# Folding only the gate columns, loading the main columns with each batch, and a reordered opening

## The diff under test

The main columns of `lwp` are no longer folded, stored and reloaded. Each step loads the batch's transposed weight (`lwT`, 256 KB) and its gate columns (`lw3_d`, 64 KB) into a new tensor `lwf`, at the start of SP's step; POOL adds the identity, ACT makes the high part, POOL the low part. Steps 0 and 1 fold gate columns alone, with five subjects' weights loaded in advance by SP; step 2 stores the eight gate parts once and then loads its own. Inputs are laid out on the host so that a partition's data is contiguous. The opening gets fourteen matmuls on a cleared buffer, the split of Wq ahead of the mask, fewer bias products, parts of batch 0 in `aT` and `x1T` made by DVE, another order of pieces on PE, and row maxima of step -1 in four banks (SN and ST by turns).

```diff
+        lwf = sb("lwf", [P, NC2, NX])
-        lwn = [yn[:, :, :], y[:, :, :]]
-        lcat = [x3[:, :, :], obb...]
-        lwst = [lwp[:, :, :, :], soft...]
+        lwn = [yn[:, :, :], y[:, :, :], msc, pe3, p3T]
+        lw3 = obb[...].rearrange("p (j c n) -> p j c n", j=SUBJ, c=NC2)
...
@@ stack_k
+            low = x1T if isinstance(b, int) and b == 0 else kp
@@ SP: stack_q
+                if isinstance(b, int) and b == 1:
+                    sp.wait_ge(sem("sn_ready"), 1 + UNITS // 2 * half)
+                low = aT if isinstance(b, int) and b == 0 else qp
...
+            def fold_load(j):
+                if j >= NLN:
+                    sp.wait_ge(fold, j - NLN + 1)
+                sp.dma_start(lwn[j % NLN], lw[j]).then_inc(ld_ln[j % NLN], 16)
...
+                def linear_load(su):
+                    sp.wait_ge(sem("lwlo"), done(t - 3))
+                    sp.dma_start(lwf[:, :, 0:D], lwT[su]).then_inc(sem("ld_lw"), 16)
+                    sp.dma_start(lwf[:, :, D:NX], lw3_d[su]).then_inc(sem("ld_lw"), 16)
@@ SP: step -2, after stack_q(1, 0, 0)
-                    sp.wait_ge(btabd, 1)
-                    sp.dma_start(lbs_d, btab).then_inc(lbsaved, 16)
+                    for j in range(NLN):
+                        fold_load(j)
@@ SP: start of a step
+                if isinstance(t, int) and t == 2:
+                    sp.wait_ge(cat, SUBJ)
+                    sp.dma_start(lw3_d..., lw3...).then_inc(lw3saved, 16)
+                if on["F"] and not (isinstance(t, int) and t == 2):
+                    su = which(1, t - 2, SUBJ - 1)
+                    linear_load(su)
                 if on["B"] and not (isinstance(t, int) and t == -1):
                     stack_q(1, t + 1, odd)
@@ SP: after the loads of xsin, adw and xr
                 if on["F"]:
-                    su = which(1, t - 2, SUBJ - 1)
                     if isinstance(t, int) and t == 2:
-                        sp.wait_ge(lsaved[0], 16 * SUBJ // 2)
-                        sp.wait_ge(lsaved[1], 16 * SUBJ // 2)
+                        su = which(1, t - 2, SUBJ - 1)
+                        sp.wait_ge(lw3saved, 16)
+                        sp.wait_ge(btabd, 1)
+                        sp.dma_start(lbs_d, btab).then_inc(lbsaved, 16)
+                        linear_load(su)
                         sp.wait_ge(lbsaved, 16)
-                    sp.wait_ge(sem("lin"), done(t - 3, 2))
-                    sp.dma_start(lwp[:]..., lws_d[su]).then_inc(sem("ld_lw"), 16)
@@ PE: before the bias products
+            pe.wait_ge(sem("hf_set"), 1)
+            for _ in range(14):
+                nc.tensor.matmul(M[2][:, 0:S], hf[:, 0:P], hf[:], start=True, stop=True)
             pe.wait_ge(sem("ld_fixed"), 16)
-            for n, w, col in ((0, "q", 4), (2, "k", 6), (4, "k", 4)):
+            for w, col, n in (("q", 0, 1), ("k", 2, 2)):
@@ PE: scores
+                    opening = isinstance(t, int) and t == -1
+                    rows_to = ST if opening and pair % 2 else SN
-                        pe.wait_ge(sem("maxed"), before(t + 1, 2 * pair))
+                        pe.wait_ge(sem("maxed"), max(0, 2 * pair - 2) if opening else before(t + 1, 2 * pair))
@@ PE: linear
-                    pe.wait_ge(sem("ld_lw"), done(t - 2, 16))
+                    pe.wait_ge(sem("lwhi"), done(t - 2))
+                    pe.wait_ge(sem("lwlo"), done(t - 2))
@@ PE: step -1, after own_keys() and queries()
-                    values("v"); keys_(); output_bias(); scores(0); own_scores(); scores(1); values("vs")
-                    scores(2) ... scores(4); rows_of_maxima(0, t + 1, odd); scores(5) ... scores(7)
+                    scores(0); scores(1); keys_(); scores(2); scores(3); own_scores(); values("v")
+                    scores(4); rows_of_maxima(0, t + 1, odd); scores(5); values("vs")
+                    scores(6); output_bias(); scores(7)
@@ POOL: step -2 no longer splits qf; diagonal(0..3) gone; after att (line 785), before queries_low
+                if on["F"]:
+                    pool.wait_ge(sem("ld_lw"), done(t - 2, 32))
+                    for c in range(NC2):
+                        nc.gpsimd.tensor_tensor(lwf[:, c, c * P:c * P + P], lwf[:, c, c * P:c * P + P], ident[:],
+                                                ALU.add).then_inc(sem("eyed"), 1)
@@ POOL: after tv (line 818), before xb (line 825)
+                if on["F"]:
+                    pool.wait_ge(sem("lwhi"), done(t - 2))
+                    pool.wait_ge(sem("lin"), done(t - 3, 2))
+                    lo(lwp[:, 1], lwf[:], lwp[:, 0]).then_inc(sem("lwlo"), 1)
@@ ACT: step -1: stack_k(1) right after stack_k(0), ahead of queries_out(); fold_high, fold_store, fold_load gone
@@ ACT: after keys_out(), before unit(8)
+                if on["F"]:
+                    act.wait_ge(sem("ld_lw"), done(t - 2, 32))
+                    act.wait_ge(sem("eyed"), done(t - 2, 2))
+                    act.wait_ge(sem("lin"), done(t - 3, 2))
+                    copy(lwp[:, 0], lwf[:]).then_inc(sem("lwhi"), 1)
@@ DVE: opening: memset of hf first, split("q") ahead of the mask; fold_low gone; step -2
-                    split("v")
+                    nc.vector.tensor_copy(aT[0][:], qf[:]).then_inc(sem("qhi"), 1)
+                    nc.vector.tensor_tensor(aT[1][:], qf[:], aT[0][:]..., ALU.subtract).then_inc(sem("qsplit"), 1)
@@ DVE: step -1: split("v"), split("o") ahead of the reductions, the output bias after them
```

More of the change, by code:

```diff
@@ L584, in step @@
                     queries()
+                    pe.wait_ge(sem("ones"), 64)
+                    scores(0)
+                    scores(1)
+                    keys_()
+                    scores(2)
+                    scores(3)
+                    own_scores()
                     free("v")
@@ L730, in step @@
                 odd = 1 - par
-                def diagonal(j):
-                    if not folding(t):
-                        return
-                    j += 4 * t
-                    m = lcat[j % 2]
-                    pool.wait_ge(ld_lc[j % 2], 16 * (j // 2 + 1))
-                    for c in range(NC2):
-                        nc.gpsimd.tensor_tensor(m[:, c, c * P:c * P + P], m[:, c, c * P:c * P + P], ident[:],
-                                                ALU.add).then_inc(eyec, 1)
                 def queries_low():
```

210 lines of the change are left out of this document (74 added, 136 removed).

## The computation

```python
# layer 0: attention, 16 heads of 16, seq1 = x, seq2 = fside; queries and own keys from seq2, other keys and values from seq1
q = (seq2 + b_self) @ Wq + bq
k = concat(seq1 + b_prev, seq2 + b_self) @ Wk + bk
v = concat(seq1, seq2) @ Wv + bv
score_prev = where(key < length[b], q . k_prev / 4, -inf);  score_self = sum(q * k_self) / 4
attn = softmax(concat(score_prev, score_self)) ... ;  x1 = x + attn @ Wo + bo
# layer 1: adapter by language id, then layer norm
y = x1 + relu(x1 @ W1[la] + b1[la]) @ W2[la] + b2[la];  x2 = x1 + norm(y) * gamma[la] + beta[la]
# layer 2: linear by subject id (8 subjects)
x3 = x2 + x2 @ weight[su].T + bias[su]
# layer 3: gate scores from x3, masked by kind, softmax, pooling of x3
s = tanh(x3 @ W1 + b1) . v;  out = x3 + (softmax(mask[kind] + s) @ x3) / count
```

## Where the time went without the edit

| | |
|---|---|
| median of 3 runs | 1001.62 us (999.35 to 1001.9) |
| the profiled execution | 1001.78 us, of which the span of its instructions is 1000.0 us |
| busy share of the span | PE 94%, DVE 69%, ACT 64%, POOL 54% |
| scores(0) of steps 0, 1, 2, 3 | 44.70, 79.51, 118.94, 146.36 us |
| length of a late step | 27.89 us (508.02 to 535.91) |

### Profiler output for the unedited kernel

One profiled execution on the slowest core, in us unless ns is written; L12 is line 12 of the kernel. 1 busy time (PEld: TensorE's weight loads), 2 busy tenths in 40 slices (PEclk: granted clock), 3 DMA queues, 4 the chain that ended last, 5 costly groups with the idle time before them and its releaser, 6 DMA issues. The chain is left out here.

```text
span 1000.0 us, 27758 instructions
## 1 busy us (share of the span) xinstructions
PE 939.9 (94%) x8672; PEld 779.0 (78%) x8672; DVE 689.6 (69%) x1547; ACT 644.9 (64%) x1417; POOL 542.6 (54%) x693
## 2 busy tenths in 40 slices
PE   6678799999999999999999999999999999999864
PEld 6457578888888888888888888888888888887553
DVE  5545367877777777777777777777777777777442
ACT  2245467777766777777766777677776677766631
POOL 4233366656555566665655555665565556554441
PEclk9688799999999999999999999999999999999977
DMA  4446345445444445544544344554454444442320
GB/s 154 133 160 226 130 155 164 155 149 165 140 141 127 136 137 162 163 147 152 163 139 135 128 135 141 162 162 147 152 162 137 131 133 133 148 143 95 103 99 32
DMA packets 120601, 141.85 MB, mean 142 GB/s; under 512 B 10581, under 2 KB 111334, under 8 KB 120550
## 3 DMA queue, kind: packets, MB, share of 16 engines
q1 hardware_dynamic: 113062, 129.91, 40.8%
q10 hardware_dynamic: 7488, 11.30, 3.4%
HBM read 76.63 MB, written 13.68 MB: 90 GB/s over the span
## 5 line engine op out<-in xcount | busy, mean ns | idle before, releaser
L1161 DVE TENSOR_REDUCE mx<-SN 128x2 f32<-128x512 f32 x512 | 329.3, 685 | 99.9 <-PE SN L486 99.9
L901 ACT ACTIVATE pt<-ST 128x512 f32<-128x512 f32 x512 | 276.6, 594 | 99.4 <-PE ST L482 97.7
L482 PE MATMUL ST<-qst,kst 64*128 64x256 f32 x1024 | 189.9, 308 | 7.7 <-DVE mx L1161 4.9
L486 PE MATMUL SN<-kst,qst 63*128 63x256 f32 x1024 | 190.2, 311 | 6.9 <-DVE mx L1161 6.9
L482 PEld LDWEIGHTS ST<-qst,kst 64*128 64x128 f32 x1024 | 137.6, 188 | 56.9 <-issue 27.6
L486 PEld LDWEIGHTS SN<-kst,qst 63*128 63x128 f32 x1024 | 137.3, 191 | 9.0 <-DVE mx L1161 7.0
L463 PE MATMUL PV<-pt,vaug 128*32 128x256 f32 x2048 | 128.1, 392 | 0.0
L726 POOL TENSOR_TENSOR ss<-xsin,ss 128x512 fp32r<-128x512 f32 x32 | 41.2, 1288 | 122.7 <-ACT ss L854 122.1
L463 PEld LDWEIGHTS PV<-pt,vaug 128*32 128x32 f32 x2048 | 61.3, 112 | 47.3 <-ACT pt L901 6.4
L726 POOL TENSOR_TENSOR x2T<-x2f,x2T 128x512 fp32r<-128x512 f32 x32 | 41.1, 1285 | 98.8 <-ACT x2T L854 98.8
L389 PE MATMUL M<-lwp,x2T 128*128 128x320 f32 x384 | 69.2, 316 | 1.0 <-DVE ob L1352 1.0
(11 more groups left out here) (135 smaller groups left out, 2016.3 us busy)
## 6 DMA issues: line engine op xcount, KB each, us to landing
qst<-qp SPq DMA_DIRECT2D x192, 128.0 KB
kst<-kp SPq DMA_DIRECT2D x183, 128.0 KB
lwp<-lws SPq DMA_DIRECT2D x32, 640.0 KB, 6.1
xsin<-in_xsT SPq DMA_DIRECT2D x31, 512.0 KB, 3.4
adw<-in_wad SPq DMA_DIRECT2D x32, 322.5 KB, 3.7
pm<-in_pmask SPq DMA_DIRECT2D x32, 257.0 KB, 2.7
xr<-in_x SPq DMA_DIRECT2D x32, 256.0 KB, 3.9
out<-ob SPq DMA_DIRECT2D x32, 256.0 KB, 2.1
```

Of the source, the lines that this page charges most:

```text
L482: keys = nc.tensor.matmul(ST[e][:, half * S:half * S + S], kst[par][lo_:lo_ + MROW + 1, pair, half * P:half * P + P], qst[par][lo_:lo_ + M ...
L486: rows_ = nc.tensor.matmul(SN[e][:, half * S:half * S + S], qst[odd][hi_:hi_ + MROW, pair, half * P:half * P + P], kst[odd][hi_:hi_ + MROW ...
L901: nc.scalar.activation(pt[:, g, :, j, :], ST[s % 2][:].rearrange("p (h q) -> p h q", h=2), ACT.Exp, scale=SCALE).then_inc(sem("exp_done"), 1)
L1161: nc.vector.tensor_reduce(out=mx[odd][:, :, 8 * (s // 8) + PH * (1 - s % 2) + s // 2 % PH], in_=SN[s % 2][:].rearrange("p (h k) -> p h k", ...
```

## Timing with the edit

The kernel now needs 2.8% less time.

The changed kernel's median is 972.42 us (971.53 to 976.02, 4 runs) beside 1001.43 (999.35 to 1001.90, 4 runs) of the kernel before: a ratio of 0.9721, 95% interval 0.9692 to 0.9750. A second set of runs, beside other kernels, gave 974.06 (970.36 to 977.39) and 0.9728 (0.9705 to 0.9750). The profiled execution took 971.53, its span is 969.7.

A forecast was written before the change was run, and what follows sets the result against it. Late steps were taken as bound by PE's work, the first 119 us by PE's waits and low clock. 1001.8 - 11.7 - 12.3 - 13.4 + 4 + 0 + 2 = 970.4, said as 970; range 964 to 977.

The forecast's parts named there:

- the likeliest case: Whole kernel: the summed terms hold and the time is 970 us, own range 964 to 977; chance 0.55.
- The opening: Up to the first scores of step 0: these come at 33 instead of 44.7, -11.7 us (bounds -14.7 and -6.7).
- The dummies may cost as much as they give: Opening: fourteen idle matmuls end between 5.4 and 8.3 us; queries gain a little from the clock, perhaps offset by their cost.
- Steps 0 and 1: PE's 13.9 us of stalls for folding weights go: step 0 takes 22.5 (-12.3), step 1 takes 26 (-13.4).
- Step 2: Its load lands late and delays POOL, ACT, then PE's sixth pair: +4 us (bounds 0 and +7).
- Late steps: 27 full steps: POOL's and ACT's new work fits their slack, 0 us (between -3 and +8).
- the slack at `pT`: Late steps: 0.96 us between gate exponentials and PE's turn; ACT's 0.74 copy leaves about 0.1 after the handover.
- The slower rival: ACT's new copy and POOL's additions reach PE every step, 1.67 each, 45 us in all: 1015 us; chance 0.06.
- The end: Step 32: ACT waits for POOL's additions after `nv`, gate's exponentials come 1.7 later: +2 us (0 to +4).
- The cold opening: Opening, steps 0 and 1 stay cold and latency-bound: step 0 starts at 37, total 982 us; chance 0.17.
- The 43 us: Added time if `mneg` on DVE waits under POOL's new subtraction in each step and PE with it; not expected.

The follow-up runs named there:

- the repeat: The changed kernel itself, unaltered, run and profiled once more against the kernel before: 974.06 us, ratio 0.9728.
- the early load: Changed kernel with the load of step 2's 256 main columns issued at the head of SP's step: 970.55 us, ratio 0.9691 to the kernel before.
- the filled gaps: Changed kernel with twelve more idle matmuls where PE stood in the opening and step 0: 971.18 us, ratio 0.9705 to the kernel before.

## Review

### Why the prediction was right

970 was forecast with a range of 964 to 977, 972.42 and 974.06 are the two medians, and the mechanisms are those of the likeliest case. Some of the closeness of the single terms is luck, as said with them.

*The opening* (-11.7 forecast, -10.84 measured) has nearly the right sum from parts of which one was mis-sized. The idle matmuls ran until 10.19, not to 5.4 to 8.3. I had taken their price from 12-matmul rows of operands in the rounded format, 0.14 and 0.24 a pass; theirs are plain f32, and a pass took 0.43 us at 1.2 GHz and 0.215 at 2.4. So queries came at 11.72 and not at 9.6, and the first pair at 20.91 and not at 19. The maxima behind it made up for half of this, which is luck: 13.0 us from the first pair to step 0, where I had left 14 for a mix of clocks. In the repeat, where the clock fell, step 0 began at 35.02 and the term was -9.68. "The dummies may cost as much as they give" was right by its test. The four banks are the larger part of this term by their test, 4.1 of waits and 5.2 of clock, and the order of pieces is worth 2.8; these are together more than the term, so they overlap. What DVE's making of the low parts of batch 0 is worth was not tested.

*Steps 0 and 1* (-12.3 and -13.4; -12.78 and -12.34): the stalls for weights went, and what was named as late next, PE itself and the dependence between a pair and its reductions, is what the waits show (2.8 us). These two steps are 25.1 of the 30.3 us. That the stalls and the low clock went is shown by the rows before and after. Which part of the change took them away is not: no run puts back the folding of the main columns, the loading by ACT with two subjects in flight, or the old layout of the inputs.

*Step 2* (+4; +3.84): the chain load, additions, rounding, exponentials, pair 5 came as written, and the early load removed it. Of the 3.84 some 1.1 to 1.8 is the clock behind it, which I had not counted; the slack I had deducted was too small by about that. So the sum is close by luck: the stall alone is 2.0 to 2.7.

*Late steps* (0; +0.73 over 27): the slack at `pT` was there, 0.33 larger than the copy and not 0.1. The slower rival needed 1.2 us a step; doubling the copy gave 0.41.

*The end* (+2; +2.59, and -1.50 in step 30, where the clock fell before and not after, so +1.09 from step 30 on): the exponentials of step 32 behind POOL's additions, as named; moving them gave it back (102.27 and 102.0, and 102.41 before the change).

The cold opening was a rival at 982 for the whole time. It is better seen as something that comes in part in some executions: in the profiled repeat the opening and step 0 took 3.7 us more than in the execution that was profiled first, and the two medians lie 0.9 and 2.5 above that execution.

*The shared ports.* `mneg` has both inputs in SBUF. Its rows with POOL idle, then beside POOL's subtraction into `kp` in step 4 and in step 6 (timelines of DVE and POOL):

```profile
26.42 0.18 DVE L1130 SCALAR_TENSOR_TENSOR mneg<-mx,nself 128x16 fp32r<-128x16 f32 x1
...
155.79 1.29 POOL L754 TENSOR_TENSOR kp<-kf,kp 128x512 fp32r<-128x512 f32 x1
...
156.67 0.44 DVE L1130 SCALAR_TENSOR_TENSOR mneg<-mx,nself 128x16 fp32r<-128x16 f32 x1
...
212.59 1.29 POOL L754 TENSOR_TENSOR kp<-kf,kp 128x512 fp32r<-128x512 f32 x1
...
212.64 1.27 DVE L1130 SCALAR_TENSOR_TENSOR mneg<-mx,nself 128x16 fp32r<-128x16 f32 x1
```

In 58 of its 64 instances it lies beside a POOL instruction that reads SBUF, and in each of them it ends 0.03 to 0.04 us behind one. The six with POOL idle took 0.16 to 0.18 us, the 58 took 0.50 on average and up to 1.27. So the mean of 0.44 in the earlier trace rows, which the prediction takes as the length of `mneg`, is for the most part a wait. DVE loses 58 x 0.32 = 18.6 us to it in the whole execution, but 17.0 before the change too (59 instances, 0.46 on average), and no wait of PE in the changed kernel's profile is for `mneg`. By the rule of the Trainium skill, "SBUF — State Buffer", section "Who interferes with whom", that I had weighed (two SBUF inputs on DVE and a read of GpSimd shut each other out) it should be so where they meet, and the trace agrees. The 43 us that it could have cost did not come: no `mneg` met the new subtraction of 640 columns, and what it waits for the others stays within DVE's slack.

### What to carry to other kernels

Price a wait of PE by the wait and by the clock that can fall with it: in the profiled executions two banks for maxima cost 4.1 us of waits and 5.2 of clock, and idle matmuls in the gaps got the second part back without shortening a wait. Work that is moved into every step is best paid by idle engines at the place where PE next waits for them: here 0.74 us went into a slack of 1.07 at one handover, and the next 0.74 would have cost 11 us. Where a loop of good steps is framed by an opening, one special step and an end, look for the load that is issued late in the special step and for the order that was made for the full pipeline but runs in the emptying one: these two and the opening, with the idle matmuls, were together worth 7 to 8 us by the medians.

### What the runs showed of the hardware

The clock fell in the opening in some executions and not in others of the same kernel. In the repeat of the changed kernel it fell at 18.9 and at 36.0, about 1 us into the work behind PE's gaps of 1.91 and 1.47 us:

```profile
17.64 1.86 PE L409 MATMUL PV<-ss,Wq 128*128 128x256 f32 x12 [1.91 <-POOL ss L754]
...
35.02 0.35 PE L508 MATMUL ST<-qst,kst 64*128 64x256 f32 x1 [1.47 <-DVE mx L1140]
```

In the execution that was profiled first the same two gaps stand ahead of 18.15 and 33.86, and it did not fall. What decides between the two stays open. The Trainium skill, "TensorE: Matmul & The Clock Gate", Part 1, says that activity releases the lower level and that it comes back on idling; the filled gaps agree (in the profiled executions of the three kernels with them it did not fall before 871 us). Multiplying by a cleared buffer was all that PE did before the first rise: with the idle matmuls at the start the trace records the clock as up from 4.3 to 7.1 us on, without them from 14.9.

DVE's rounding of Wq took 2.40 to 2.54 us in all ten profiled executions in which it fell beside POOL's subtraction and memset (here the changed kernel):

```profile
5.01 1.27 POOL L754 TENSOR_TENSOR ss<-xsin,ss 128x512 fp32r<-128x512 f32 x1 [0.64 <-POOL kst L743]
...
5.85 2.45 DVE L1099 CAST Wq<-pt 128x512 fp32r<-128x512 f32 x1 [1.46 <-DMA pt<-in_wq]
6.21 1.81 POOL L743 MEMSET qst<- 128x2048 f32 x1
...
9.86 0.43 DVE L1099 CAST Wk<-pt 128x512 fp32r<-128x512 f32 x1
```

It ends 0.28 us after the memset; the same operation for Wk, with POOL idle, takes 0.43. With the memset moved to DVE it took 0.70, beside the end of the subtraction. The Trainium skill, "SBUF — State Buffer", section "Who interferes with whom", says that copies and casts of DVE can enter two-port modes, in which DVE and GpSimd exclude each other for a whole instruction; these rows agree with it. The memset of GpSimd reads nothing and still held the rounding back, for 1.7 to 1.8 us more than the subtraction alone, though the row of the rounding begins ahead of the memset's.
